# Splitting of weights in a ViT tower: an owner table, moved copies, early table loads, the gate exponential on GpSimd

## The diff under test

A table says which engine makes which low part; GpSimd has 25 of them as before, but 3, 4, 5, 9, 10, 32, 33, 37, 38 in place of 3, 5, 7, 9, 11, 33, 35, 37, 39. High copies that stood ahead of the attention (up to three in a row) are made one at a time: ahead of it (not in layer 2), behind the first exponential, two behind the context copies, one behind the second norm. One-element activations load the tables of Sqrt, Exp and Gelu at chosen places. The exponential of the gate becomes e to a power on GpSimd.

```diff
--- before.py
+++ after.py
@@ -85,6 +85,11 @@
     return SPLITS.index((kind, layer, e))
 
 
+LOW_BY_POOL = {m for m in range(len(SPLITS)) if m in (3, 4, 5, 9, 10, 32, 33, 37, 38) or (12 < m < 32 or m > 40) and m % 2}
+POOL_LOWS = (6, 11, 34, 39)
+DVE_LOWS = (7, 12, 35, 40)
+
+
 class Tally:
 
 
@@ -166,6 +171,7 @@
         lg, top, topf = sb("lg", [S, EXPERTS]), sb("top", [S, 8]), sb("topf", [S, 8])
         topi = sb("topi", [S, 8], U32)
         gsc = sb("gsc", [S, 4])
+        euler, table_bait = sb("euler", [S, 1]), sb("table_bait", [1, 2])
         cw1, cw2, cw = sb("cw1", [S, EXPERTS]), sb("cw2", [S, EXPERTS]), sb("cw", [S, EXPERTS])
 
         def bank(name):
@@ -257,7 +263,7 @@
 
         def low_by(m):
 
-            return m % 2 if m > 1 else 0
+            return int(m in LOW_BY_POOL)
 
         def low_done(m):
 
@@ -342,6 +348,8 @@
 
             nc.gpsimd.memset(warm[:, :], 0.0).then_inc(warm_ready, 1)
             nc.gpsimd.memset(exponent[:, :], -0.5)
+            nc.gpsimd.memset(euler[:, :], float(_np.e))
+            nc.gpsimd.memset(table_bait[:, :], 0.0)
             nc.gpsimd.memset(ones[:, :], 1.0)
             nc.gpsimd.memset(patch_row[:, CLS:S], 1.0)
             nc.gpsimd.memset(patch_row[:, 0:CLS], 0.0)
@@ -378,8 +386,10 @@
                     inverse_root(rstd[:, k:k + 1], ms[:, k:k + 1], EPS_RMS).then_inc(rstd_ready, 1)
                     first = split_no("qk0", layer) + SPLIT_SLOTS
                     if which == 1:
-                        split_at = low_parts(nc.gpsimd, pool, 1, split_at, first - 1)
+                        split_at = low_parts(nc.gpsimd, pool, 1, split_at, POOL_LOWS[layer])
                     elif layer in MOE_LAYERS:
+                        pool.wait_ge(diff_ready, MOE_LAYERS.index(layer) + 1)
+                        nc.gpsimd.tensor_tensor(gsc[:, 1:2], euler[:, :], gsc[:, 0:1], ALU.pow).then_inc(ediff_ready, 1)
                         pool.wait_ge(cw_ready, MOE_LAYERS.index(layer) + 1)
                         split_at = low_parts(nc.gpsimd, pool, 1, split_at, first + 1)
                 for e in range(1, blocks_of(layer)):
@@ -770,6 +780,10 @@
                     copy(split[m % SPLIT_SLOTS][:, 0, :], raw[m % RAW_SLOTS][:, 0:SLOT]).then_inc(hi_ready, 1)
                 return max(at, upto)
 
+            def table_of(function):
+
+                nc.scalar.activation(table_bait[:, 1:2], table_bait[:, 0:1], function)
+
             def transposed_probs(before, g):
                 act.wait_ge(pT_full, before + g + 1)
                 copy(probT[:, g], tp[g][0:S, 0:HG * S].rearrange("p (j n) -> p j n", j=HG)).then_inc(pT_ready, 1)
@@ -780,6 +794,8 @@
                                      accum_out=ms[:, k:k + 1]).then_inc(ms_ready, 1)
 
 
+            act.wait_ge(consts_ready, 1)
+            table_of(ACT.Sqrt)
             x_main(0)
             act.wait_ge(in_small, 16)
             copy(gate_split[:, 0], gate[:, :, :, :]).then_inc(gate_hi_ready, 1)
@@ -803,6 +819,7 @@
 
                 act.wait_ge(max_ready, g + 1)
                 nc.scalar.activation(mx[:, g], mx[:, g], ACT.Sqrt, scale=1.0 / DC).then_inc(root_ready, 1)
+            table_of(ACT.Exp)
             for g in range(2):
 
                 act.wait_ge(sub_ready, g + 1)
@@ -817,7 +834,10 @@
                 first = split_no("qk0", layer) + SPLIT_SLOTS
                 x_main(k)
                 mean_square(k)
-                split_at = high_parts(split_at, first - 1)
+                if layer and layer - 1 in MOE_LAYERS:
+                    table_of(ACT.Exp)
+                if not (layer and layer - 1 in MOE_LAYERS):
+                    split_at = high_parts(split_at, min(split_at + 1, first))
 
                 act.wait_ge(rstd_ready, k + 2)
                 for half in range(2):
@@ -828,6 +848,8 @@
                 for half in range(2):
                     act.wait_ge(low_full, 2 * layer + half + 1)
                     nc.scalar.activation(prob[:, half].rearrange("p (b j) n -> p b (j n)", b=2), scores(half)[0:S, :, 0:HP * S], ACT.Exp).then_inc(exp_ready, 1)
+                    if half == 0:
+                        split_at = high_parts(split_at, min(split_at + 1, first))
                 transposed_probs(2 * (layer + 1), 0)
                 for half in range(2):
                     act.wait_ge(proj_full["v"], 2 * layer + half + 1)
@@ -837,12 +859,12 @@
                 for half in range(2):
                     act.wait_ge(ctx_full, 2 * layer + half + 1)
                     copy(ctxT[:, half * HP:(half + 1) * HP, :], scores(half)[:, 0, 0:HP * S].rearrange("p (j n) -> p j n", j=HP)).then_inc(ctxa_ready, 1)
-                split_at = high_parts(split_at, first)
+                split_at = high_parts(split_at, min(split_at + 2, first + 3))
 
                 k = ln_no(layer, 2)
                 x_main(k)
                 mean_square(k)
-                split_at = high_parts(split_at, first + 1)
+                split_at = high_parts(split_at, min(split_at + 1, first + 3))
                 act.wait_ge(rstd_ready, k + 2)
                 for e in range(blocks_of(layer)):
                     n = ffn_no(layer, e)
@@ -854,9 +876,7 @@
                         nc.scalar.activation(hid[n % 2][:, b * HALF:(b + 1) * HALF], hid_banks(e)[b][0:S, 0:HALF],
                                              ACT.Gelu if e else ACT.Relu, scale=rstd[:, k:k + 1]).then_inc(hid_a_ready, 1)
                     if layer in MOE_LAYERS and e == 0:
-
-                        act.wait_ge(diff_ready, MOE_LAYERS.index(layer) + 1)
-                        nc.scalar.activation(gsc[:, 1:2], gsc[:, 0:1], ACT.Exp).then_inc(ediff_ready, 1)
+                        table_of(ACT.Gelu)
                     if layer not in MOE_LAYERS:
                         for part in range(2):
                             act.wait_ge(hT_full, 2 * n + part + 1)
@@ -1007,7 +1027,6 @@
                 first = split_no("qk0", layer) + SPLIT_SLOTS
                 x_tail(k)
                 dve.wait_ge(rstd_ready, k + 2)
-                split_at = low_parts(nc.vector, dve, 0, split_at, first - 7)
                 for half in range(2):
                     dve.wait_ge(proj_full["q"], 2 * layer + half + 1)
                     nc.vector.tensor_scalar(tok["q"][:, half * HALF:(half + 1) * HALF], big[2 * half][0:S, 0:HALF], rstd[:, k:k + 1], None,
@@ -1026,7 +1045,7 @@
                     dve.wait_ge(ctxa_ready, 2 * layer + half + 1)
                     part = ctxT[:, half * HP:(half + 1) * HP, :].rearrange("p j n -> p (j n)")
                     nc.vector.tensor_tensor(part, part, scores(half)[:, 1, 0:HP * S], ALU.mult).then_inc(ctxd_ready, 1)
-                split_at = low_parts(nc.vector, dve, 0, split_at, first - 3)
+                split_at = low_parts(nc.vector, dve, 0, split_at, DVE_LOWS[layer])
                 dve.wait_ge(o_full, layer + 1)
 
                 rows_for(ln_no(layer, 2), h_pad, o_added, lambda out, cols, twice: nc.vector.tensor_tensor(
@@ -1036,7 +1055,7 @@
                 x_tail(k)
                 dve.wait_ge(rstd_ready, k + 2)
                 if layer in MOE_LAYERS:
-                    split_at = low_parts(nc.vector, dve, 0, split_at, first - 1)
+                    split_at = low_parts(nc.vector, dve, 0, split_at, DVE_LOWS[layer] + 1)
                 for e in range(blocks_of(layer)):
                     n = ffn_no(layer, e)
                     if e == 0:
@@ -1046,7 +1065,8 @@
                         dve.wait_ge(hid_full, 2 * n + 2)
                         nc.vector.tensor_scalar(hid[n % 2][:, HALF:F], hid_banks(0)[1][0:S, 0:HALF], rstd[:, k:k + 1], 0.0,
                                                 ALU.mult, ALU.max).then_inc(hid_d_ready, 1)
-                        split_at = low_parts(nc.vector, dve, 0, split_at, first - 1)
+                        if layer not in MOE_LAYERS:
+                            split_at = low_parts(nc.vector, dve, 0, split_at, DVE_LOWS[layer] + 1)
                         if layer in MOE_LAYERS:
                             two_largest(MOE_LAYERS.index(layer))
                     before = hTd_count(layer, e)
@@ -1066,7 +1086,7 @@
                         if part or layer not in MOE_LAYERS:
                             ins.then_inc(hTd_ready, 1)
                         if part == 0 and layer not in MOE_LAYERS:
-                            split_at = low_parts(nc.vector, dve, 0, split_at, first + 1)
+                            split_at = low_parts(nc.vector, dve, 0, split_at, DVE_LOWS[layer] + 2)
                     if layer in MOE_LAYERS and e == 0:
                         expert_weights(MOE_LAYERS.index(layer))
                     if e >= 2:
```

## The computation

```python
h = tok(x)                                   # 64 patches + 2 class tokens, 192 wide
h = h + complex_attention(layernorm(h))      # |q k*| scores, 12 heads of 16
x = layernorm(h)
for i in range(4):                           # 12 heads of 64
    nx = w * x * rsqrt(mean(x * x) + 1e-6)
    attn = softmax(q @ k.T + bias)           # q, k, v: 192 -> 768
    x = x + (attn @ v) @ attn_o[i]           # 768 -> 192
    nx = t5_layer_norm(x, ln2[i])
    y = relu(nx @ ffn_wi[i]) @ ffn_wo[i]     # 192 -> 768 -> 192
    if i in (1, 3):                          # 8 experts, the two largest gates, softmax over the two
        y = y + sum_e cw[:, e] * (gelu(nx @ w1[e]) @ w2[e])
    x = x + y
out = h + t5_layer_norm(x, ln_f)
```

## Where the time went without the edit

| | before |
|---|---|
| median of 3 runs | 214.99 us |
| the profiled execution's own time | 215.7 us |
| its span on core 2, the slowest | 214.2 us |
| spans of the 8 cores | 206.1 to 214.2 us |
| mean granted clock of the cores | 0.932 to 0.979 |
| PE busy | 194.8 us (91%), 1500 instructions |
| VectorE, ScalarE, GpSimd busy | 120.0, 115.8, 95.3 us |
| high copies, ScalarE, 52 | 58.9 us, 1.16 us each |
| low parts, GpSimd, 25 | 81.8 us, 3.25 and 3.41 us each |
| chain that ended last | PE 66%, DMA 10%, issue 8%, ScalarE 6%, VectorE 6% |

### Its profile

How to read it: one execution, slowest core, us unless ns; L and a number is a source line. 1 busy time by engine, 2 the same in 40 slices (tenths; PEclk the granted TensorE clock), 3 DMA queues, 4 the chain that set the end, 5 groups by cost and what they waited for, 6 DMA issues and landing times.

```text
span 214.2 us, 4709 instructions; the slowest of 8 cores (206.1 to 214.2 us)
## 1 busy us (share of the span) xinstructions
PE 194.8 (91%) x1500; PEld 120.9 (56%) x1500; DVE 120.0 (56%) x265; ACT 115.8 (54%) x191; POOL 95.3 (45%) x72
## 2 busy tenths in 40 slices
PE   6769978999889899999999968989989999999991
PEld 2422525465455665566778736654646655766791
DVE  0022575237663264699987722483616458999562
ACT  0052389746427474699866362744375539992300
POOL 4011003592105901099999970001095014999701
PEclk9975599799999999999999995799999999999999
DMA  6976999130491620649799991019527033740000
GB/s 134 262 266 155 291 310 338 54 110 3 108 370 77 244 89 0 222 116 299 204 317 337 314 373 42 0 30 360 166 52 281 0 93 134 255 187 0 0 3 13
DMA packets 9837, 35.38 MB, mean 165 GB/s; under 512 B 1957, under 2 KB 2195, under 8 KB 9813
## 3 DMA queue, kind: packets, MB, share of 16 engines
q1 hardware_dynamic: 9813, 35.07, 50.2%
HBM read 35.01 MB, written 0.06 MB: 164 GB/s over the span
## 4 chain that ended last, share of the span: by engine, by line
PE 66%; DMA 10%; issue 8%; ACT 6%; DVE 6%; SPq 1%; POOL 1%; POOLq 0%; DVEq 0%; ACTq 0%
PE big L394 44%; PE sc L394 14%; DMA raw<-weights 10%; PE tp L472 5%; DVE split L273 3%; ACT split L749 1%; ACT v_tok L752 1%; DVE hidT_lo L920 1%; POOL bias_split L369 1%; ACT probT L749 1%; PE tp L394 1%; ACT k_tok L752 1%; ACT prob L830 1%; ACT csq L798 1%; PE tp L465 0%
## 5 line engine op out<-in xcount | busy, mean ns | idle before, releaser
L273 POOL TENSOR_TENSOR split<-raw,split 128x1152 fp32r<-128x1152 f32 x19 | 61.3, 3250 | 8.0 <-DVE cw L943 7.2
L749 ACT ACTIVATE split<-raw 128x1152 fp32r<-128x1152 f32 x40 | 44.9, 1159 | 5.7 <-DMA raw<-weights 5.7
L273 DVE TENSOR_TENSOR split<-raw,split 128x1152 fp32r<-128x1152 f32 x21 | 36.6, 1745 | 2.9 <-POOL rstd L341 1.0
L394 PE MATMUL big<-split,xT_hi 128*66 128x384 f32 (+1 forms) x192 | 36.6, 363 | 0.0
L340 POOL TENSOR_SCALAR rstd<-ms 66x1 f32<-66x1 f32 x9 | 1.9, 216 | 68.4 <-ACT sq L779 68.3
L394 PE MATMUL big<-split,hidT_hi 128*66 128x192 f32 x240 | 26.0, 256 | 0.3
L394 PEld LDWEIGHTS big<-split,hidT_hi 128*66 128x66 f32 x240 | 21.8, 137 | 3.9 <-issue 3.7
L394 PEld LDWEIGHTS big<-split,xT_hi 128*66 128x66 f32 (+1 forms) x192 | 17.0, 141 | 12.0 <-issue 9.9
L394 PE MATMUL big<-warm 128*128 128x512 bf16 x59 | 20.0, 460 | 4.1 <-POOL warm L343 1.7
L273 POOL TENSOR_TENSOR split<-wc_sb,split 128x1152 fp32r<-128x1152 f32 x6 | 20.5, 3413 | 7.2 <-DVE cw L943 7.2
L394 PE MATMUL big<-split,xT_lo 128*66 128x384 f32 (+1 forms) x96 | 23.1, 384 | 0.0
(11 more groups left out here) (157 smaller groups left out, 288.8 us busy)
## 6 DMA issues: line engine op xcount, KB each, us to landing
raw<-weights SPq DMA_DIRECT2D x40, 576.0 KB, 6.2
tokw<-weights SPq DMA_DIRECT2D x6, 576.0 KB, 5.6
wc_sb<-weights SPq DMA_DIRECT2D x6, 576.0 KB, 6.3
o_raw<-weights SPq DMA_DIRECT2D x4, 576.0 KB, 9.4
wc_sb<-wcomplex SPq DMA_DIRECT2D x1, 768.0 KB, 7.6
tokw<-tok_w SPq DMA_DIRECT2D x2, 288.0 KB, 4.7
bias<-bias_rows SPq DMA_DIRECT2D x1, 204.2 KB
patch_sb<-patches SPq DMA_DIRECT2D x1, 198.0 KB, 3.0
```

Source lines behind the costliest of these rows:

```text
L273: engine.tensor_tensor(w[:, 1, :], raw[m % RAW_SLOTS][:, 0:SLOT], w[:, 0, :].bitcast(F32), ALU.subtract).then_inc(lo_ready[parity], 1)
L394: return nc.tensor.matmul(out_ap, lhsT, rhs, start=first, stop=last, **kw)
L749: return nc.scalar.activation(dst, src, ACT.Copy)
```

## On the chip

The edit cost 4.7% of the run time.

The changed kernel took 224.7 us (median of 4 runs, 224.04 to 228.23) beside 215.25 us for the kernel before (4 runs, 213.3 to 218.56). The ratio is 1.047, 95% interval 1.033 to 1.061. Some executions of each kernel show cores at a lower clock and a time some per cent longer; the ratios leave these out, medians and ranges do not, and where those left did not settle a ratio none is given. The profiled execution took 224.35 us; its slowest core, core 3, spans 222.8 us.

What follows compares the result with a forecast made beforehand. TensorE is busy 91% of the span, so time can only be won where it stands still or runs at the lower clock. Gains of 8.7 less losses of 2.6 give net 6.1 of 214.99; predicted 209.2 us, range 205.8 to 212.8.

Steps and rivals of the forecast that it cites:

- Early Sqrt load: 0.8 gained, and 0.6 before the first exponential: First table load, 1.28 us ahead of the x0T copy, made early gives about 0.8 us; the load before the first exponential about 0.6.
- One VectorE subtraction fewer before the second residual of layer 0: 0.8 gained: In layer 0, one low-part subtraction fewer on VectorE ahead of the second residual gives about 0.8 us.
- Start of layers 1 and 3, 0.6 each: ScalarE's queue of weight copies costs about 0.6 us at the start of each of these layers, counted as gains.
- Layer 2: 2.47 us of wait for k_tok and 2.8 of clock gained: Attention of layer 2: without weight copies before k_tok, TensorE's 2.47 us wait goes, and about 2.8 us of lower clock.
- The idea about the clock: Attention of layer 2: its granted clock of 0.66, against 1.00 in layer 3, follows the k_tok wait and costs about 2.8 us.
- h_pad of layer 2 0.5 late, of layer 3 0.4: A subtraction before h_pad needs the second ScalarE copy after the context: 0.5 us lost in layer 2, 0.4 in layer 3.
- Dense block of layer 2, 1.65: A subtraction must follow a copy made only after the second hidT_hi, putting about 1.65 us between hidden rows and their low part.
- The gate's exponential on GpSimd has slack: The gate exponential moved to GpSimd has slack there, so no loss was counted.
- The way to the other side, 216 us, by a new gap in the dense block of layer 2 that lowers the clock of layer 3: Some 3 us of gap lowers layer 3's attention clock; early stages slow, weights arrive later: 216 us; slower by over 1%, 0.05.

## Looking back

### Why the prediction was wrong

The prediction was 209.2 us with a range of 205.8 to 212.8; measured were 224.7.

**The main cause.** The change moved work in time without changing its amount, and at three places it put a piece where TensorE had to wait for it. (a) In layers 2 and 3 a GpSimd low part became ready just when VectorE had to write inv_diag (the diagonal matrix of the inverse softmax sums, needed next by TensorE), and VectorE stood until GpSimd was through: 2.79 us for an instruction of 0.57. In layer 3, where that attention grew from 16.7 to 21.3 us, the clock was low as well, 0.52 in its first sixth and 0.68 in its second half, where it had been 1.00. With GpSimd held until inv_diag was written the attention of layer 3 took 18.2 us, and 16.5 on the two cores that also kept the clock at 1.00; with the old owners and their places it took 16.3. (b) One more GpSimd part stood behind the router of layer 1; with one number changed so that it was made earlier, the experts of layer 1 went from 44.2 back to 40.5 us. (c) In the dense block of layer 2 the low part of matrix 36, VectorE's, waited for a high copy that came too late; with the high copies at their old places the block went from 10.9 back to 9.1 us, and the attention of layer 3 behind it began at a clock of 1.00.

With the high copies back at their old places and the one GpSimd part made earlier, which undoes (a), (b) and (c), and with the owner table kept, the kernel still took 219.7 us, since three high copies now stood behind the early Exp table load of layer 2. Without that load it took 212.8 us beside 216.0 for the kernel before. In the changed kernel itself no copies stand behind that load, and TensorE waits for k_tok of layer 2 on no core, so no wait puts the load among its losses; the changed kernel without that load alone was not run.

**Step by step.**

- *Early Sqrt load: 0.8 gained, and 0.6 before the first exponential.* Right, and a little small: the two stages became 1.1 us shorter each, though the second also varies with the clock. With the early loads (but for that of layer 2) and the gate's exponential on GpSimd put alone into the kernel before, it took 214.2 us beside 216.0, ratio 0.988 (0.982 to 0.994).
- *One VectorE subtraction fewer before the second residual of layer 0: 0.8 gained.* The step is right. Six of the eight cores showed a wait of 0.7 us for h_pad there before and none after, and the shortest time of this attention went from 16.6 to 15.8 us. The median of the stage rose by 1.2 us all the same, because on five cores the clock was 0.68 to 0.90, as it was on others before.
- *Start of layers 1 and 3, 0.6 each.* Right for layer 1 (0.7, on all cores). In layer 3 it was buried under the 4.7 us that attention lost.
- *Layer 2: 2.47 us of wait for k_tok and 2.8 of clock gained.* This step failed, and it was 5.3 of the 8.7 us of gains. The wait did go, on every core; but the attention of layer 2 grew by 1.3 us. The 2.47 us had been read from the slowest core, which had stood in a DMA wait. In the same execution the other seven waited 0.5 to 0.7 us at that place, and their clock in the second half of that attention was still 0.66 to 0.82. And new waits took the place of the old one: inv_diag took 2.8 us there too, a low part of VectorE 3.63, TensorE waited 1.1 us for the one and, on seven cores, 1.3 to 1.5 for h_pad behind the other, and the clock was 0.68 to 0.84 in the second half. The idea about the clock was not empty: with only the owners and their places as before the change, that half ran at 0.97 to 1.00 on five cores.
- *h_pad of layer 2 0.5 late, of layer 3 0.4.* The order was right in layer 2, the size not. The sum took 1.35 us for VectorE's low part, its time alone; with GpSimd reading beside it the part took 3.63 us on core 3, 2.3 more. In layer 3 TensorE did not wait for h_pad.
- *Dense block of layer 2, 1.65.* Right: 1.8. (The same gap is called "some 3 us" further on; TensorE's longest wait there was 2.1.)
- *The gate's exponential on GpSimd has slack.* Right: with the loads and this alone, the experts of layer 1 take 40.5 us as before.
- *No term for the experts of layer 1.* Missing. The prediction counted GpSimd's parts (25, as before) and not where they stand. With nine of them behind the router the queue was full already (in that stage on core 2 GpSimd was busy for 32.3 of 40.5 us and stood 7.2 of the rest until the router was through), and a tenth moved every later load.
- *No term for VectorE and GpSimd at once.* Missing, and the dearest. The page before shows it, had it been read that way: GpSimd's parts have a mean of 3.25 us over the whole kernel, though one alone takes 2.6 us (core 2 at 125.60), and VectorE's have a mean of 1.75 us where one alone takes 1.34.
- *The way to the other side, 216 us, by a new gap in the dense block of layer 2 that lowers the clock of layer 3.* That mechanism came: at the start of the attention of layer 3 eight matmuls took 2.41 us that had taken 1.38, and with the gap in the dense block taken out (the high copies at their old places) it began at a clock of 1.00. It had been given, with all other ways to be slower, a chance of 0.05.
- *The sum.* Its terms give 208.9, and 209.2 was said; nothing hangs on the difference.

inv_diag and the low parts of VectorE read two operands from SBUF (the on-chip memory that the engines share), and in the traces they end only after the GpSimd instruction that began first (2.79 us for 0.57, 3.63 for 1.35), while the multiplication that writes ctxT, with one operand in PSUM (the memory of TensorE's results), keeps its 0.36 us. The Trainium skill, SBUF — State Buffer, section "Who interferes with whom", says the same: a VectorE instruction with two SBUF inputs contends with a GpSimd instruction that reads SBUF, and the later one blocks until the first is done. By that rule, the traces agree.

The table load took 1.28 us; in the kernel before with the early loads put in, it began 0.02 us after the instruction ahead of it had ended, and the call behind it began 1.29 us after the load did, so 1.3 us was its whole price. The Trainium skill, ScalarE: Activation LUTs, section "What ACT_TABLE_LOAD costs", gives about 1283 ns for the load, which agrees, and about 1380 ns of drain with each switch, which these traces do not show; here the measurement decides.

### What to carry to other kernels

When a change moves work between two engines, write down for each moved piece what makes it ready, when that is, and which instruction on the path stands on the other engine at that moment; equal counts say nothing. A gain read on the slowest core is a gain only if the other cores show it too, since the slowest is slowest partly by chance. An early table load is free only in a queue that is idle: ahead of three copies and of the rows that TensorE waits for, 1.5 us of load and call cost 5 to 7 here.

### What the runs showed of the hardware

- A VectorE multiplication of 66x396 with both inputs in SBUF took 2.79 us beside a GpSimd subtraction of 128x1152 that had started 0.27 us earlier, and 0.57 us otherwise. It ended 0.43 us after GpSimd's.
- VectorE's subtraction of 128x1152 took 1.35 us alone, or when it began first, and 2.58 to 3.77 us where it began while GpSimd's ran; GpSimd's took 2.63 us alone and 3.8 us in the stretches where both engines subtract.
- Short stops of TensorE cost more than their length, since the granted clock fell behind them (1.00 is 2.4 GHz, 0.5 is 1.2 GHz, and a mean between them is a mixture). In one execution the five cores with a wait of 3.1 us had a dense block of 15.4 to 15.6 us behind it at a granted clock of 0.61, the three with 1.4 to 1.7 us one of 10.9 to 11.4 us at 0.95 to 1.00; undisturbed it takes 9.1 us. In another kernel every core had a wait of 2.0 us inside an attention; its mean clock was 0.65 on six cores and 0.84 on two. Why attentions with waits of 0.5 to 0.7 us also showed 0.66 to 0.82 in their second half was not settled.
